# Seven products for each pair of tiles in a ternary down projection, eight tiles behind

**Profile.** How to read it: one execution, slowest core, us unless ns; L and a number is a source line. 1 busy time by engine, 2 the same in 40 slices (tenths; PEclk the granted TensorE clock), 3 DMA queues, 4 the chain that set the end, 5 groups by cost and what they waited for, 6 DMA issues and landing times.

```text
span 1201.9 us, 22438 instructions; the slowest of 8 cores (1190.9 to 1201.9 us)
## 1 busy us (share of the span) xinstructions
PE 1119.8 (93%) x8816; PEld 512.6 (43%) x8838; DVE 706.6 (59%) x999; ACT 603.4 (50%) x815; POOL 119.4 (10%) x186
## 2 busy tenths in 40 slices
PE   3998998999888877999999999999999999999998
PEld 1443443444434433444444444444444444444443
DVE  2368787687777734688874544544544544543343
ACT  3336687888787887244443334334333333332400
POOL 2011134123231330000000000000000000000000
PEclk9999899999999999999999999999999999999999
DMA  9999989967999885567784453444443433332572
GB/s 280 314 330 330 273 284 336 321 232 227 308 312 304 255 296 159 186 187 213 221 200 111 97 123 97 97 123 97 99 121 97 102 92 97 77 99 71 119 145 78
DMA packets 152983, 225.56 MB, mean 188 GB/s; under 512 B 108144, under 2 KB 112368, under 8 KB 137520
## 3 DMA queue, kind: packets, MB, share of 16 engines
q1 hardware_dynamic: 149040, 214.28, 61.3%
q0 software_dynamic: 3840, 9.84, 2.8%
HBM read 148.19 MB, written 46.53 MB: 162 GB/s over the span
## 4 chain that ended last, share of the span: by engine, by line
PE 75%; DMA 9%; ACT 8%; POOL 4%; issue 2%; DVE 2%; SPq 0%; POOLq 0%; DVEq 0%
PE sc L775 37%; PE av L797 16%; ACT E L876 7%; PE pj L611 6%; PE pj L729 5%; PE av L704 4%; PE sc L657 4%; PE sc L797 2%; DMA ring<-wqk 2%; DMA ring<-wg 2%; DMA ring<-wv 2%; POOL E L1232 2%; POOL swp L1213 2%; PE su L704 2%; DMA ring<-wu 1%
## 5 line engine op out<-in xcount | busy, mean ns | idle before, releaser
L876 ACT ACTIVATE E<-sc 128x1024 bf16<-128x1024 f32 (+1 forms) x288 | 264.6, 979 | 50.8 <-PE sc L657 50.7
L899 ACT ACTIVATE sg<-sc,st 128x512 bf16<-128x512 f32 x128 | 87.8, 686 | 331.1 <-PE sc L775 331.0
L775 PE MATMUL sc<-TU,xqT 128*128 128x512 fp8e4 x1024 | 241.9, 379 | 0.0
L775 PE MATMUL sc<-TG,xqT 128*128 128x512 fp8e4 x1024 | 241.9, 379 | 0.0
L797 PE MATMUL av<-TD,hqT 128*128 128x512 fp8e4 x896 | 195.7, 379 | 0.0
L1121 DVE TENSOR_TENSOR h<-sc,sg 128x512 f32<-128x512 f32 x128 | 88.4, 691 | 162.5 <-PE sc L775 153.8
L611 PE MATMUL pj<-xT,wqk 128*64 128x512 bf16 (+1 forms) x928 | 133.0, 398 | 21.4 <-DVE xT L964 20.9
L775 PEld LDWEIGHTS sc<-TU,xqT 128*128 128x128 bf16 x1024 | 100.2, 98 | 120.8
L775 PEld LDWEIGHTS sc<-TG,xqT 128*128 128x128 bf16 x1024 | 100.2, 98 | 120.8
L797 PEld LDWEIGHTS av<-TD,hqT 128*128 128x128 bf16 x896 | 87.7, 98 | 105.7
L704 PE MATMUL av<-E,V 128*32 128x256 bf16 (+2 forms) x2432 | 100.0, 274 | 22.1 <-POOL E L1232 14.3
(11 more groups left out here) (88 smaller groups left out, 872.1 us busy)
## 6 DMA issues: line engine op xcount, KB each, us to landing
ring<-wg SPq DMA_DIRECT2D x28, 1024.0 KB, 17.0
ring<-wu SPq DMA_DIRECT2D x28, 1024.0 KB, 12.3
ring<-wd SPq DMA_DIRECT2D x16, 1024.0 KB, 11.7
dstg<-wd SPq DMA_DIRECT2D x16, 1024.0 KB, 6.6
hqs<-hq SPq DMA_DIRECT2D x64, 256.0 KB, 3.0
ring<-wqk SPq DMA_DIRECT2D x8, 1024.0 KB, 13.5
ring<-xu SPq DMA_DIRECT2D x8, 1024.0 KB, 25.5
swp<-QK POOLq DMA_DIRECT2D x64, 128.0 KB, 8.6
```

Source lines behind the costliest of these rows:

```text
L775: ins = e.matmul(bank[n % 2], xqT[t % 2][:, kc, :], W[:, n, kc * 512:(kc + 1) * 512], start=(kc == 0), stop=(kc == 7))
L876: on(e.activation(E[s % NE][:, :, a:z], SC[s % 2][:, :, a:z], AF.Exp, bias=-CSTAB, scale=0.125), s_sc, s + 1).then_inc(s_exp, 1)
L899: on(e.activation(sg[n % 2], G[n % 2], AF.Silu, scale=col(t, 19)), s_g, i + 1).then_inc(s_sg, 1)
```

**Timings so far.**

| what | value |
|---|---|
| time, median of 3 runs | 1204.69 us (1199.13 to 1207.01) |
| the profiled execution: its time, span of the slowest core | 1203.49 us, 1201.9 us |
| spans of the eight cores | 1190.9 to 1201.9 us |
| TensorE busy | 1119.8 us (93%) |
| VectorE busy | 706.6 us (59%) |
| ScalarE busy | 603.4 us (50%) |
| GpSimd busy | 119.4 us (10%) |
| granted TensorE clock, mean | 0.989 |
| mean DMA rate | 188 GB/s |

**Task.**

```python
def _weight_quant(w):
    scale = 1.0 / jnp.clip(jnp.mean(jnp.abs(w)), 1e-05)
    wq = jnp.clip(jnp.round(w * scale), -1.0, 1.0) / scale
    ...
def _act_quant(x):
    scale = 127.0 / jnp.clip(jnp.max(jnp.abs(x), axis=-1, keepdims=True), 1e-05)
    xq = jnp.clip(jnp.round(x * scale), -128.0, 127.0) / scale
    ...
def _bitlinear(x, w):
    return jnp.einsum('bsi,oi->bso', _act_quant(x), _weight_quant(w))
gate = jax.nn.silu(_bitlinear(x, w_gate))
up = _bitlinear(x, w_up)
return _bitlinear(gate * up, w_down)
...
x = _layernorm(x + _L0_attn_ref(x, L0_attn_w_qkv, L0_attn_w_out), axis=-1)
x = _layernorm(x + _L0_ffn_ref(x, L0_ffn_w_gate, L0_ffn_w_up, L0_ffn_w_down), axis=-1)
```

**Patch.** Two tiles of tokens form a pair. The pair's activations are split in two halves of tokens and two of the inner dimension (a and b of the first tile, c and d of the second, each 128 tokens x 2048), and the down weights in two halves of the inner dimension and two of the columns. A pair is then seven products, each with an operand of 128 tokens x 2048 and one of 2048 x 512, sixteen matmuls into one bank, where the direct form has eight such products. VectorE makes the sums a+d, a+b, b-d, c-a and c+d in fp16; every product is added, with its sign, into one or two of the four quarters of the pair's output, which start as the residual and are normalised where they lie. GpSimd makes five of the seven weight operands (B11 and B22 sums and the like, small integers in fp8, the other two being B21 and B22 themselves) while the tiles 0 to 6 run, and they are stored to DRAM as seven matrices of 1 MB. In place of the resident TD there are three slots of 8 KB a partition for them, loaded on GpSimd's queue for each product of pairs 0 to 3, and four more slots once the up weights have been read for the last time; from pair 4 on all seven stay in SBUF. The down projection runs eight tiles behind gate and up, half a pair per tile, a product after every second chunk. After the last tile the pairs 4 and 5 take turns product by product, then come pair 6 and pair 7. Products rotate over three banks. A product waits for its operands and for the reads of the bank's last product.

```diff
+    d_td = nc.dram_tensor("tds", [7, 128, 8 * 1024], FP8, kind="Internal").ap()
...
+        TS = [at("TS", o + i * 8 * K, [128, 16, 512], FP8) for o, n in ((o_V, 3), (o_ring, 4)) for i in range(n)]
+        tdst = [at("tdst", o_V + i * 9 * K, [128, 9 * 1024], FP8) for i in range(2)]
+        hq = at("hq", o_V + 24 * K, [128, 8, 512], F16)
...
-        LAGD = 4
+        LAGD = 8
+        NPAIR = NT // 2
+        SET_OF = (0, 0, 0, 0, 0, 2, 1, 0)
+        BEFORE = {1: 0, 2: 1, 3: 2, 4: 3, 7: 4}
+        YR_OF = (0, 1, 0, 1, 0, 2, 3, 4)
+        DUNIT = [3 * x for x in range(16)]
+        SLOT_OF = (2, 3, 1, 0, 5, 6, 4)
+        A_OF = (0, 3, 4, 5, 1, 2, 6)
+        A_NEED = (1, 2, 5, 6, 7, 9, 8)
+        GOES = (((0, 1, 1), (1, 1, 1)), ((0, 0, 1), (1, 0, 1)), ((0, 0, 1), (1, 1, 1)), ((0, 0, -1), (0, 1, 1)),
+                ((0, 0, 1),), ((1, 0, 1), (1, 1, -1)), ((1, 1, 1),))
+        S_BANKS = (AV[0], AV[1], SU)
+        PROD = [(p, k) for p in range(4) for k in range(7)]
+        PROD += [(p, k) for k in range(7) for p in (4, 5)] + [(p, k) for p in (6, 7) for k in range(7)]
+        prod_no = {pk: y for y, pk in enumerate(PROD)}
+        FINISH = [0, 1, 2, 3, 4, 5, 6, 7, 8, 10, 9, 11, 12, 13, 14, 15]
+        finish_no = {t: i for i, t in enumerate(FINISH)}
+        reads_upto = []
+        read_before = {}
+        count, last_into = 0, {}
+        for p, k in PROD:
+            for tok, hf, sign in GOES[k]:
+                read_before[p, k, tok, hf] = last_into.get((p, tok, hf), 0)
+                count += 1
+                last_into[p, tok, hf] = count
+            reads_upto.append(count)
+        def t_slot(p, k):
+            y = 7 * min(p, 4) + k
+            return (y % 3, y // 3 + 1) if y < 31 else (y - 28, 1)
+        def prods_after(t, n):
+            p = (t - LAGD) // 2
+            if t < LAGD or n % 2 == 0:
+                return []
+            if t % 2 == 0:
+                return [(p, n // 2)]
+            return [(p, 4 + n // 2)] if n < 7 else []
...
-            def down(t, dst, last):
-                order = [(kc, hf) for kc in range(32) for hf in range(2)]
-                if last:
-                    order = [(kc, hf) for hf in range(2) for kc in range(32)]
-                for kc, hf in order:
-                    if kc == 0:
-                        if t == 0:
-                            sy.wait_ge(s_ao, 32)
-                        elif t < NT - LAGD:
-                            sy.wait_ge(s_ev, 2 * (t - 1) + hf + 1)
-                        elif t == NT - LAGD:
-                            sy.wait_ge(s_sg, 8 * NT)
-                        else:
-                            sy.wait_ge(s_ev, 2 * (t - 2) + hf + 1)
-                    if kc % 8 == 0:
-                        sy.wait_ge(s_hT, 4 * t + kc // 8 + 1)
-                    if kc % 2 == 0:
-                        sy.wait_ge(s_td, kc // 2 + 1)
-                    ins = e.matmul(dst[hf], hqT[:, kc, :], TD[:, kc, hf * 512:(hf + 1) * 512],
-                                   start=(kc == 0), stop=(kc == 31))
-                    if kc % 8 == 7 and hf == 1:
-                        ins.then_inc(s_dn, 1)
-                    elif kc == 31:
-                        ins.then_inc(s_dh, 1)
-            for t in range(NT + LAGD):
-                td = t - LAGD
-                if t < NT:
-                    if t + 2 < NT:
-                        outproj(t + 2, 0, range(8))
-                    for n in range(8):
-                        gate_up(t, n)
-                        if n == 1 and t + 2 < NT:
-                            outproj(t + 2, 1, range(8))
-                    if td >= 0:
-                        down(td, AV, False)
+            def product(p, k):
+                y = prod_no[p, k]
+                ts, n = t_slot(p, k)
+                sy.wait_ge(s_A[p % 2], 9 * (p // 2) + A_NEED[k])
+                sy.wait_ge(s_ts_in[ts], 16 * n)
+                if y < 2:
+                    sy.wait_ge(s_ao, 32)
+                elif y == 2:
+                    sy.wait_ge(s_ln, 32)
                 else:
-                    down(td, AV if (t - NT) % 2 else G, td == NT - 1)
+                    sy.wait_ge(s_wa, reads_upto[y - 3])
+                for kc in range(16):
+                    ins = e.matmul(S_BANKS[y % 3], AQ[SET_OF[p]][A_OF[k]][:, kc, :], TS[ts][:, kc, :],
+                                   start=(kc == 0), stop=(kc == 15))
+                ins.then_inc(s_prod, 1)
+            for t in range(NT):
+                if t + 2 < NT:
+                    outproj(t + 2, 0, range(8))
+                for n in range(8):
+                    gate_up(t, n)
+                    if n == 1 and t + 2 < NT:
+                        outproj(t + 2, 1, range(8))
+                    for p, k in prods_after(t, n):
+                        product(p, k)
+            for p, k in PROD[28:]:
+                product(p, k)
...
-            def hconv(t, g):
-                if t:
-                    sy.wait_ge(s_dn, 4 * (t - 1) + g + 1)
-                on(e.tensor_scalar(hqT[:, g * 8:(g + 1) * 8, :].rearrange("p a b -> p (a b)"),
-                                   hraw[:, g * 8:(g + 1) * 8, :].rearrange("p a b -> p (a b)"), -RND16, None,
-                                   ALU.add), s_hr[g], 16 * (t + 1)).then_inc(s_hT, 1)
-            def evac(t, src):
-                sy.wait_ge(s_yr[t % 2], 16 * (t // 2 + 1))
-                if t:
-                    sy.wait_ge(s_ot, 32 * t)
+                link(e.tensor_scalar(ndsc[:, t:t + 1], col(t, 30), dmean, -1.0 / 127.0, ALU.mult, ALU.mult))
+            def flat(ap):
+                return ap.rearrange("p a b -> p (a b)")
+            def to_int(p, i):
+                A = flat(AQ[SET_OF[p]][i])
+                on(e.tensor_scalar(A, A, -RND16, None, ALU.add), s_hr[i + 4 * SET_OF[p]],
+                   32 * (1 if SET_OF[p] else min(p, 5) + 1)).then_inc(s_A[p % 2], 1)
+            def mix(p, k):
+                a, b, c, d, x5, x6, x7 = [flat(A) for A in AQ[SET_OF[p]]]
+                if k in (2, 3, 6) and p in BEFORE:
+                    sy.wait_ge(s_prod, prod_no[BEFORE[p], k] + 1)
+                n = 9 * (p // 2)
+                if k == 2:
+                    ins = on(e.tensor_tensor(x5, a, d, ALU.add), s_A[p % 2], n + 2)
+                elif k == 3:
+                    ins = on(e.tensor_tensor(x6, a, b, ALU.add), s_A[p % 2], n + 3)
+                elif k == 4:
+                    ins = on(e.tensor_tensor(b, b, d, ALU.subtract), s_A[p % 2], n + 6)
+                elif k == 6:
+                    ins = on(e.tensor_tensor(x7, c, a, ALU.subtract), s_A[p % 2], n + 4)
+                else:
+                    ins = on(e.tensor_tensor(c, c, d, ALU.add), s_A[p % 2], n + 8)
+                ins.then_inc(s_A[p % 2], 1)
+            def read(p, k):
+                n = prod_no[p, k]
+                for tok, hf, sign in GOES[k]:
+                    t = 2 * p + tok
+                    y = half(yr[YR_OF[p]][tok], hf)
+                    sy.wait_ge(s_yr[YR_OF[p]], 32 * (1 if p > 4 else p // 2 + 1))
+                    sy.wait_ge(s_wa, read_before[p, k, tok, hf])
+                    on(e.scalar_tensor_tensor(y, S_BANKS[n % 3], (dsc if sign > 0 else ndsc)[:, t:t + 1], y,
+                                              ALU.mult, ALU.add), s_prod, n + 1).then_inc(s_wa, 1)
+                for i, (tok, hf, sign) in enumerate(GOES[k]):
+                    if not any((tok, hf) == g[:2] for m in range(k + 1, 7) for g in GOES[m]):
+                        t = 2 * p + tok
+                        link(on(e.bn_stats(cols2(t, 6 * hf, 6), half(yr[YR_OF[p]][tok], hf)),
+                                s_wa, reads_upto[n] - len(GOES[k]) + i + 1))
+            def stats2(t):
+                chained(e.bn_aggr(cols2(t, 12, 2), cols2(t, 0, 12))).then_inc(s_st2, 1)
+            def norm2(t):
+                y = yr[YR_OF[t // 2]][t % 2]
+                link(on(e.reciprocal(cols2(t, 15, 1), cols2(t, 14, 1)), s_rt2, finish_no[t] + 1))
                 for hf in range(2):
-                    on(e.scalar_tensor_tensor(half(y2, hf), src[hf], dsc[:, t:t + 1], half(yr[t % 2], hf),
-                                              ALU.mult, ALU.add),
-                       *((s_dh, t + 1) if hf == 0 else (s_dn, 4 * t + 4))).then_inc(s_ev, 1)
-                    link(on(e.bn_stats(cols2(t, 6 * hf, 6), half(y2, hf)), s_ev, 2 * t + hf + 1))
-                chained(e.bn_aggr(cols2(t, 12, 2), cols2(t, 0, 12))).then_inc(s_st2, 1)
-            def norm2(t):
-                link(on(e.reciprocal(cols2(t, 15, 1), cols2(t, 14, 1)), s_rt2, t + 1))
-                for hf in range(2):
-                    chained(e.tensor_scalar(half(y2, hf), half(y2, hf), cols2(t, 12, 1), cols2(t, 15, 1),
+                    chained(e.tensor_scalar(half(y, hf), half(y, hf), cols2(t, 12, 1), cols2(t, 15, 1),
                                             ALU.subtract, ALU.mult)).then_inc(s_o, 1)
-            for t in range(NT + LAGD):
```

(304 more changed lines are left out.)

91 lines of the change are left out of this document (29 added, 62 removed).

**Estimate beforehand.** TensorE was taken as the bound where the change acts: 1204.7 - 27.7 us of matmuls removed + 5 us of waits = 1182 us, range 1174 to 1196; faster by over 1% 0.84, within 1% 0.12, slower by over 1% 0.04.

**Effect.** Change in run time: +1.5%.

The kernel became slower: the ratio to the kernel before is 1.0147, 95% interval 1.0108 to 1.0185. Four executions took 1220.16, 1223.13, 1240.47 and 1259.35 us, against a median of 1204.63 us before. The ratio goes by the two shortest, since in the longest one half of the chip ran at a lower granted clock (0.91 to 0.92), and the third was left out for its length alone, with 0.965 to 0.985 on its cores.

What follows compares the result with a forecast made beforehand.

Steps and rivals of the forecast that it cites:

- TensorE's saving: Down projection: 896 matmuls in place of 1024, so 128 x 0.216 = 27.7 us of TensorE time removed, all on the path.
- The allowance of 5 us for waits: Last four pairs: 5 us added because a product must wait until one of three PSUM banks is read.
- VectorE about level with TensorE in the tail: Last four pairs: VectorE's work estimated at 24.4 us a pair against TensorE's 24.2 us.
- the rival that was named: VectorE paces the last 97 us and delays gate and up: 32 us replacing 5, about 1209 us; no separate chance given.
- The loads of weights, 31 MB, fit beside a DMA share of 0.4: Weight loads for the products: 31 MB claimed to fit beside the existing DMA traffic, with no time added for them.

**Why the prediction was wrong.**

**The main cause.** The changed kernel is slower because, where it goes over to its tail of 28 products, the DMA transposes that fetch the activations run beside 1 MB loads of weights that the kernel before did not have. SyncE's queue issues transposes one after another. In the profiled execution (1240.47 us) six of them held it for 74.5 us on the slowest core, and TensorE stood still for 50.0 us; the best core still lost 11.6. With the same transposes and no loads of weights from pair 3 on, the kernel took 0.9861 of the time before (0.9829 to 0.9893); with the loads kept and plain copies of the same bytes in place of the transposes from pair 4 on, 0.9860 (0.9825 to 0.9896). Either half of the pair taken away turns 1.5% slower into 1.4% faster, so it is the two together.

**TensorE's saving: right.** The prediction said that 128 matmuls fewer at 0.216 us remove 27.7 us. They did. A pair of tiles with gate, up and output projection and a pair's products took 87.1 us, where 288 + 112 matmuls at 0.216 make 86.4. Undisturbed, the tail (what is left after the last gate or up matmul) took 99.3 us on several cores: 448 matmuls at 0.216 are 96.8 us, and one wait took 2.5.

**The allowance of 5 us for waits: too small, and for the wrong thing.** The prediction meant it for products that wait until VectorE has read a bank. Apart from the late transposes, some 11.5 us came back on nearly all cores, always in the same places, none of it from banks unread in the tail. Each pair's first product waits for its first conversion, which stands in VectorE's order behind a chunk of gate and up: 0.7 us in each of three pairs; 6.7 us at tile 14, of which 4.0 are the wait, with no output projection left to bridge it, and the rest came with TensorE's granted clock, which fell to 0.5 of full, the 1.2 GHz level, in that pause; 2.5 us at the start of the tail. That leaves 27.7 - 11.5 = 16.2 us, or a ratio of 0.987; 0.986 was measured with either half of the main cause away. So this term was mis-sized, but by itself it would have left the time at about 1188 us, inside the range of 1174 to 1196.

**VectorE about level with TensorE in the tail: right.** It was estimated at 24.4 us a pair against 24.2. On a core past its wait TensorE was busy 50.00 of 50 us and VectorE 47.03, which is 22.8 us in 24.2:

```profile
core 7: us, PE busy (x) PEld busy (x) DVE busy (x) ACT busy (x) POOL busy (x), PEclk, DMA share, GB/s
...
1100.00:1150.00 50.00, 50.00 (x233) 22.69 (x232) 47.03 (x72) 0.81 (x4) 0.00 (x0) 1.00 0.76 169
```

So the rival that was named, a tail and a phase of gate and up held back by VectorE and a time of 1209 us, did not happen, though the time ended on that side and beyond it.

**"The loads of weights, 31 MB, fit beside a DMA share of 0.4": the step that failed.** They are 35 loads of 1 MB, not 31, and while gate and up run they fit: with a DMA share of 0.71 to 0.79 from 700 to 900 us TensorE was busy 198.6 of 200 us. But the share of 0.4 was the kernel before's mean from 700 to 900 us (it was 0.66 from 560 to 700), and such a mean says nothing of the changeover. There pair 4's last quarter can't be fetched before a product of pair 3 has released its buffer. Pair 5's operands, both residuals, three loads and then four more go out within some 30 us, and the last of pair 4's transposes is needed about 10 us into the tail. The prediction did not ask when each transfer could start, what ran beside it and when its data was wanted; what it put at nothing cost 50.0 us on the slowest core of the profiled execution. The kernel before had transposes at a like rate in its tail (four in 14 us, where the new tail takes eight in 24), and they landed within 7.2 us on every core; it had no loads of weights there.

The trace shows that transposes were late before the changeover too. Around 970 us, beside the loads for pair 3, they took 18.0 to 32.8 us to land on seven of the eight cores. With no loads from pair 3 on, none there took over 12. No product waited for them, since their data was wanted later; the changeover took this slack away.

**How much of it is which load.** Four of the loads go out together when tile 15's last up matmul ends. With these four left out the ratio was 1.0002, and with the four kept but sent after pair 4's last quarter had landed, 0.9961 (0.9933 to 0.9990), the shortest time of the kernels that do the whole computation. The loads before them, three of which go out during tile 15, account for what is left: a longest tail of 120.7 us without the four, 100.7 us without any from pair 3 on. Fetching pair 4's last quarter ahead of pair 5's moved most of the wait to pair 5 (1.0108), and with the loads held back behind both pairs TensorE waited up to 13.6 us for weights instead (0.9986).

**Slowest of eight.** Before, the second phase took the same time on every core to 0.1 us, and cores differed by 11 us through the first phase. After, the tail took 112.7 to 153.8 us in the profiled execution, and in each of the four executions another core was slowest. On the mean core the second phase grew by 4.3 us only (715.7 to 720.0: -27.7 + 11.5 + 20.5 for the late transposes); the slowest core paid the rest.

**What stays open.** Why a transpose holds the queue so long beside the loads is not shown by a run of its own. A transpose here is 1024 packets of 256 bytes, and the trace shows how few of them pass while loads of 8 KB packets are under way. On core 0, packets under 512 bytes went at 59 per us from 1070 to 1130 us beside loads, and at 530 per us from 1140 to 1154 us without; on core 7 at 51 (1076 to 1084 us) and 595 (1088 to 1100 us):

```profile
DMA packets 4235, 6.70 MB, mean 112 GB/s; under 512 B 3522, under 2 KB 3522, under 8 KB 3522
...
DMA packets 7578, 2.17 MB, mean 155 GB/s; under 512 B 7427, under 2 KB 7427, under 8 KB 7576
```

The time is not always spent in the packets themselves: one of 256 bytes took 24 ns in the mean on core 0 before and 87 ns after (1040 to 1100 us), but on core 7 after, where transposes were late too, 25 ns. The Trainium skill, "DMA: Bandwidth & Descriptors", Queues, rings and completion order, says that each DMA engine takes turns between the queues that have work, a packet at a time, a packet there being a group of descriptors. That both kinds of packets went on side by side, slowed, agrees with it; the turns themselves the trace does not show, and smaller pieces for the loads, which would test it, were not tried. Nor is it shown why one core is hit four times as hard as the next.

**What to carry to other kernels.**

When a change takes arithmetic away and pays in traffic, price the traffic at the changeover between phases and not by the mean DMA share: list what each transfer must wait for, when its data is wanted, and what else is under way then. DMA transposes were the ones to protect here, since one queue issues them in turn and the 1 MB loads beside them stretched it. Send loads that are wanted later behind them, but no further than they can bear: held back behind both pairs, the weights made TensorE wait up to 13.6 us themselves. And where the time is that of the slowest of eight cores, a wait whose length varies from core to core costs its longest, not its mean.

**What the runs showed of the hardware that was not expected.**

- A DMA transpose of 256 KB held the issuing queue for 1.2 us at least and for 29.2 us at most, beside loads from another queue. A plain copy of the same bytes held it 0.33 to 1.64 us beside the same loads, though it landed no sooner (medians of 8.2 to 10.9 us on the eight cores against 5.9 to 6.8, and at most 19.3 to 26.1 us against 19.3 to 28.8 on seven cores and 54.8 on the eighth).
- So a transpose was not as good as a copy when other loads ran. The Trainium skill, "Advanced Engine Details and Errata", X-Bar Transpose (TRN2), says that transpose DMAs are as fast as regular ones; by the median landing this case bears that out, by the queue's time it does not.
- On core 0 the times of the DMA packets added up to more than the engines' whole time (share 1.21) while 110 to 116 GB/s were moved for 50 us; in the same kernel before the changeover 193 GB/s were moved at a share of 0.71. With the loads landed, SyncE's queue alone, mostly transposes, filled 0.97 of the engines' time at 155 GB/s (core 0, 1140 to 1154 us). A high DMA share was no sign of a high rate.
- After the pause of 50 us the granted clock stood at 0.5, the 1.2 GHz level, and the next product's sixteen matmuls took 6.47 us against 3.62:

```profile
1143.45 6.47 PE L845 MATMUL av<-TS,AQ 128*128 128x512 fp8e4 x16 [50.03 <-DVE yr L1213]
1149.76 3.62 PE L845 MATMUL su<-TS,AQ 128*128 128x512 fp8e4 x16
```
